# A vision tower with routed experts: GpSimd waits for the landing of its last stores at the end of its program

### What is the reference?

```python
h = _L0_tok_ref(x, L0_tok_W, L0_tok_b, L0_tok_token, L0_tok_pos)      # patches @ W + b, token, positions
h = h + _L0_attn_ref(_layernorm(h, axis=-1), L0_attn_lambda_real, ...)
#   bu = inputs @ b_bar; states = scan(lambda_bar * state + bu); 2 * real(states @ C) + D * inputs
h = h + _L0_ffn_ref(_layernorm(h, axis=-1), L0_ffn_w_gating, L0_ffn_gamma, L0_ffn_w1, L0_ffn_w2)
#   idx1 = argmax(softmax(x @ w_gating)); out = gate1 * (gelu(layernorm(x) @ w1[idx1]) @ w2[idx1])
return h
```

### What does the change do?

After GpSimd's last tile, its program gets six waits: one for each slot's semaphore, for the count that all stores of the slot together reach (576 for the slots 0 to 3, 512 for 4 and 5). SyncE's waits stay. Nothing else differs.

```diff
@@ -1442,6 +1442,8 @@
 
             plan_full()
             for_tiles(pool, store_tile)
+            for v in range(V):
+                pool.wait_ge(stored[v], 16 * TJ * ((NT - v + V - 1) // V))
```

### Where does the old version spend its time?

How to read it: one execution, slowest core, us unless ns; L and a number is a source line. 1 busy time by engine, 2 the same in 40 slices (tenths; PEclk the granted TensorE clock), 3 DMA queues, 4 the chain that set the end, 5 groups by cost and what they waited for, 6 DMA issues and landing times.

```text
span 888.3 us, 18760 instructions
## 1 busy us (share of the span) xinstructions
PE 836.6 (94%) x4501; PEld 636.6 (72%) x4501; DVE 744.1 (84%) x3126; ACT 491.2 (55%) x1240; POOL 637.5 (72%) x712
## 2 busy tenths in 40 slices
PE   6999999999899899899899879999999999999991
PEld 4667766676667676667677567888888888888891
DVE  3699998999899899899899987878888787888871
ACT  2344443444335344335344327878787887878780
POOL 0167776777677677677677678878878787877874
PEclk8999999999999999999999989999999999999996
DMA  7335434344444444434533044768787878878760
GB/s 261 116 125 190 163 140 162 130 175 155 154 140 141 150 173 157 157 136 139 196 117 114 28 148 107 239 221 296 246 304 237 302 259 271 292 238 310 240 232 14
DMA packets 68594, 163.82 MB, mean 184 GB/s; under 512 B 10153, under 2 KB 44151, under 8 KB 55216
## 3 DMA queue, kind: packets, MB, share of 16 engines
q1 hardware_dynamic: 54864, 136.54, 44.9%
q0 software_dynamic: 12960, 26.26, 8.9%
q10 hardware_dynamic: 704, 0.37, 0.2%
HBM read 77.33 MB, written 28.84 MB: 120 GB/s over the span
## 4 chain that ended last, share of the span: by engine, by line
DVE 38%; PE 37%; issue 14%; ACT 4%; POOL 3%; DMA 1%; POOLq 0%; DVEq 0%; ACTq 0%
DVE states L1154 7%; DVE decayed L1146 6%; PE ps_o L601 4%; DVE st L999 4%; DVE st L1098 4%; PE ps_o L599 4%; PE ps_o L598 4%; DVE v_t L1186 4%; ACT u_t L762 3%; PE ps_rank L630 2%; PE ps_h L621 2%; PE ps_bu L599 2%; PE ps_bu L598 2%; PE ps_bu L601 2%; DVE mv L1110 1%
## 5 line engine op out<-in xcount | busy, mean ns | idle before, releaser
L1432 POOL DMA_INDIRECT out<-xm,place_i x208 | 248.8, 1196 | 63.3 <-issue 50.8
L1271 POOL DMA_INDIRECT lists<-rows,dest x197 | 201.0, 1020 | 55.3 <-issue 46.1
L738 ACT ACTIVATE u_b<-ps_ht,nmr,rs 128x128 f32<-128x128 f32 x197 | 74.3, 457 | 267.2 <-DVE nmr L1125 267.2
L491 PE MATMUL ps_h<-xm,wm 128*128 128x512 f32 x392 | 179.8, 602 | 4.7 <-DMA wt<-w_tail 4.7
L1230 DVE TENSOR_TENSOR hidden<-xm,hidden 128x512 fp32r<-128x512 f32 x156 | 103.6, 692 | 59.1 <-ACT xm L821 59.1
L491 PEld LDWEIGHTS ps_h<-xm,wm 128*128 128x128 f32 x392 | 72.0, 194 | 77.2 <-issue 72.4
L505 PE MATMUL ps_o<-rhs_v,v_t 128*128 128x134 f32 x394 | 85.6, 299 | 19.7 <-DVE states L1154 18.7
L505 PEld LDWEIGHTS ps_o<-rhs_v,v_t 128*128 128x128 f32 x394 | 63.5, 192 | 47.8 <-issue 24.8
L1256 POOL TENSOR_TENSOR ve<-mv,eps_t 128x4 f32<-128x4 f32 (+1 forms) x100 | 19.2, 192 | 106.6 <-DVE mv L1110 104.8
L1146 DVE SCALAR_TENSOR_TENSOR decayed<-states,lam,ps_bu 128x256 f32<-128x256 f32 x196 | 93.2, 476 | 0.0
L1256 POOL TENSOR_TENSOR rows<-ve,half_t 128x8 f32<-128x8 f32 (+1 forms) x50 | 87.1, 1743 | 4.2
(11 more groups left out here) (257 smaller groups left out, 2080.9 us busy)
## 6 DMA issues: line engine op xcount, KB each, us to landing
w_t<-w_all SPq DMA_DIRECT2D x55, 1024.0 KB, 5.1
xm<-x_main SPq DMA_DIRECT2D x49, 1024.0 KB
xm<-lists SPq DMA_DIRECT2D x44, 264.0 KB, 6.6
xt<-x_tail SPq DMA_DIRECT2D x49, 152.0 KB
out<-xm,place_i POOLq DMA_INDIRECT x208
lists<-rows,dest POOLq DMA_INDIRECT x197, 2.4
raw<-w SPq DMA_DIRECT2D x12, 256.0 KB, 3.6
xm<-lists SPq DMA_DIRECT2D x16, 132.0 KB, 3.0
```

Of the source, the lines that this page charges most:

```text
L491: pe.matmul(ps_h[:], wm[:, c, :], xm[:, XSLOT[q], c, :], start=(c == 0), stop=False)
L1271: pool.indirect_dma_start(out=lists, out_offset=bass.IndirectOffsetOnAxis(ap=dest[:, qs, t:t + 1], axis=0), in_=rows[:, qs, t, R_H:R_H + L ...
L1432: pool.indirect_dma_start(out=out, out_offset=bass.IndirectOffsetOnAxis(ap=place_i[:, v, j:j + 1], axis=0), in_=res[:, v, j, :], in_offset ...
```

### What were the times without the change?

| | before |
|---|---|
| median of 3 runs | 888.82 us |
| the profiled execution's own time | 890.1 us |
| its span in the profile | 888.3 us |
| busy: TensorE, VectorE, GpSimd, ScalarE | 836.6, 744.1, 637.5, 491.2 us |
| mean granted TensorE clock | 0.977 |
| GpSimd's stores to `out` (L1432) | 208, mean 1196 ns |

### What did the forecast say?

The prediction took GpSimd's chain of indirect stores (0.97 us each, 0.30 us between) to bound the tail. To 888.82 us it added half of up to 1.16 us of delayed closing work, giving 889.3 us, range 887.4 to 890.8.

### Faster or slower?

Run time stayed within half a per cent, up by 0.15%.

With GpSimd's six waits the kernel takes 890.87 us (median of 20 runs, 888.82 to 892.29) against 889.47 us (20 runs, 887.94 to 891.15) for the kernel before, timed beside it: a ratio of 1.0015, 95% interval [1.0008, 1.0022], so 1.3 us longer (1.4 us between the two medians; here and below the ratio on record is not exactly that of the medians), with 0.7 to 2.0 us inside the interval. The forecast of 889.3 us (887.4 to 890.8) was too low, by little.

A forecast was written before the change was run, and what follows sets the result against it.

The forecast's parts named there:

- The program waits for the same landings on SyncE already, so the new waits hold GpSimd for at most 1.16 us: Program end: SyncE already waits for the same counts; new waits hold GpSimd at most from 878.82 to 879.98 us, 1.16 us.
- The program can't end before SyncE is released; if the 8.3 us behind that begin when the last engine arrives, the edit costs nothing: Idle stretch from SyncE's release at 879.98 us to 888.30 us: if SyncE sets it, only a few semaphore checks are added.
- If GpSimd has closing work of its own, up to 1.16 us moves behind the landing; half of that is my middle: GpSimd's end: closing work done between 878.82 us and the landing moves behind it, up to 1.16 us; half taken, 889.3 us.
- GpSimd may close faster once its stores have landed: Faster rival, program end: closing after the landing takes 2 us or so out of the 8.3 us, 886.8 us; chance 0.15.
- Closing starts later and meets one more hold-up of 1.16 us, 891.1 us: Slower rival, program end: GpSimd's closing, longest in the 8.3 us, starts 1.16 us later plus another 1.16 us hold-up; chance 0.15.

### Why was the prediction wrong?

The cause, outright: GpSimd's program closes with a DRAIN (the last instruction of each engine's program, behind which all engines meet) that needs 9.2 us from the moment when GpSimd has nothing left to do, and this closing is the last thing to end in the kernel before as well. In the trace the six waits make these 9.2 us begin 1.55 us later, and nothing else ends late enough to hide it: the kernel took 890.87 us instead of 889.47 us, by the ratio of the times 1.3 us more, with 0.7 to 2.0 us in the interval. The seven traces:

| kernel | GpSimd's last operation, or its held waits and the branch behind them, over, us | its DRAIN ends, us | difference, us | from the last store's end, us |
|---|---|---|---|---|
| before | 878.82 | 888.05 | 9.23 | 9.23 |
| with the six waits | 878.5 | 887.72 | 9.22 | 10.77 |
| one 1.07 us operation instead of the waits | 876.90 | 886.13 | 9.23 | 10.31 |
| the six waits, counts long reached | 878.41 | 887.69 | 9.28 | 9.28 |
| SyncE held for 5.2 us | 878.08 | 887.27 | 9.19 | 9.19 |
| six waits on GpSimd, none on SyncE | 878.4 | 887.62 | 9.22 | 10.79 |
| four operations, 6.51 us, instead of the waits | 885.61 | 894.85 | 9.24 | 15.77 |

In the two rows with 878.5 and 878.4 us the first figure is the DRAIN's own start, so the difference is its recorded length; in the others it is the end of GpSimd's last operation.

The steps of the prediction, in short, and what became of each:

- "The program waits for the same landings on SyncE already, so the new waits hold GpSimd for at most 1.16 us": the size of the hold was right (1.15 us from the last store to the landing in the trace after), but it was not the whole delay. Behind the landing come the remaining checks and the branch out of the program, from 878.1 to 878.5 us: 0.4 us. Where the waits are met ahead of time these steps run under the stores and cost nothing (with counts long reached, the DRAIN ended 9.28 us behind the last store). Behind a wait that holds, they stand in the open. Together 1.55 us.
- "The program can't end before SyncE is released; if the 8.3 us behind that begin when the last engine arrives, the edit costs nothing": the first half is true and decides nothing. SyncE closes in 7 ns and then waits for GpSimd, whose closing ends 7.7 us later. With SyncE held for another 5.2 us GpSimd's closing still ended 9.19 us behind the last store.
- "If GpSimd has closing work of its own, up to 1.16 us moves behind the landing; half of that is my middle": the step that failed. The mechanism was named, and the term was then put at half, 0.58 us, where the traces show 1.55 us: it counts in full, with 0.4 us of steps behind it. It was halved because the chain, the busy times and the one wait that were read leave open what fills the last 8 us. The trace of the kernel before could have closed this: SyncE waits 7.9 us for another engine after its release, and the records of the line that closes the programs name GpSimd's DRAIN, of 14.85 us, which ends 0.1 us ahead of the meeting of all engines. With them the sum is 1.16 us in full, and 889.98 us on the 888.82 us then known.
- The rest of the miss is mostly the base: 888.82 us was the median of 3 runs, and beside the change the same kernel took 889.47 us in 20. Of the 1.57 us between the 889.3 us forecast and the 890.87 us measured, 0.65 us is this, 0.82 us the halved and incomplete term (0.58 us against 1.40 us between the medians), and 0.1 us a slip in the sum: 888.82 + 0.58 is 889.4 us.
- "GpSimd may close faster once its stores have landed": it does not. The closing took 9.23 us with the last stores on their way and 9.22 us behind their landing; with four operations, 6.5 us of other work, behind the last store it took 9.24 us.
- "Closing starts later and meets one more hold-up of 1.16 us, 891.1 us": the first half of this rival is what happens; the hold-up was invented for the price, and what there is is the 0.4 us of steps behind the wait. That 891.1 us lies near the 890.87 us is in part luck: the rival's delay of 2.3 us is 0.8 us too long, and the base that it is added to 0.65 us too low.

### What carries over to other kernels?

At the end of a program look up which engine closes last, in the records of the line that closes the programs, not in busy times; a wait shown at that line need not name the right engine (here it was put down to TensorE). A wait for the landing of stores costs nothing on an engine with a short closing (SyncE: 7 ns, and 7.7 us to spare in the trace of the kernel before) and its full length, plus the instructions behind it, on the engine whose closing is the longest. A duplicate of a wait is not free because another engine does it already: what matters is which engine's last step sets the end, and for an effect of 1.5 us the tail is better read from the last store on than from times that spread by several us.

### What had not been expected of the hardware

GpSimd's closing takes 9.2 us from the engine's last work in all seven traces (9.19 to 9.28 us), whether its indirect stores are on their way, just landed, or landed several us before. What it does in that time no record shows, and no run here changed its length. The three other engines that compute close at once: in the kernel before, the DRAINs of ScalarE (0.63 us), TensorE (0.70 us) and VectorE (1.16 us) end within 0.1 us of these engines' last operations, whose time they hold; for ScalarE that is 869.2 + 0.63 = 869.83 us against 869.19 + 0.60 = 869.79 us, for VectorE 870.6 + 1.16 = 871.76 us against 870.53 + 1.13 = 871.66 us:

```profile
869.19 0.60 ACT L810 ACTIVATE u_b<-ps_o 128x512 f32<-128x512 f32 x1 [1.52 <-PE ps_o L613]
870.53 1.13 DVE L1219 SCALAR_TENSOR_TENSOR xm<-ps_rank,xm 128x128 f32<-128x128 f32 x4 [1.93 <-PE ps_rank L630]
```

SyncE's DRAIN took 0.007 us behind its waits, and 0.37 us in the kernel where it had none and came to it straight from its last weight loads. The Trainium skill, page "VectorE: DVE Perf Modes", section "The DRAIN you can't avoid", tells of DRAINs of the runtime's preamble and postamble that take about 12 ns on all five engines. The DRAINs here are recorded at a line of the kernel and took 7 to 19949 ns, so they are not of that one length; no run here shows the page's own.

GpSimd's sequencer comes to its last instructions well ahead of the engine: with the waits already met it passed them at 874.1 us and reached the DRAIN at 874.5 us, while the engine executed stores until 878.41 us. A DRAIN's recorded length (14.85 us in the kernel before, 13.19 us with the waits already met, 19.95 us with four operations behind the last store) thus mixes the rest of the engine's work with the closing itself.
